# The query projection of a fused attention kernel: float32r parts replaced by scaled float16 parts

## The chip, the cores and the metric

The kernel runs on one core of a Trainium2 chip. The metric is the device time of one execution in microseconds; the number to predict is its median over a few runs. One execution is profiled as well, and all rows below come from that one.

## What is computed

The reference runs two layers over 2 x 2048 tokens of width 512. Each layer is a cross attention to a context of 77 tokens and a feed-forward part (the first a mixture of 16 experts behind a further attention over the batch, the second a tree of gated nodes). The change lies in the first cross attention, of 16 heads of 32 dimensions, and there in its first line:

```python
def _L0_xattn_ref(encoded, decoded, Wq, bq, Wk, bk, Wv, bv, gamma, beta):
    q = decoded @ Wq.T + bq
    k = encoded @ Wk.T + bk
    v = encoded @ Wv.T + bv
    ...
    attn = jax.nn.softmax(qk, axis=-1)
    z = jnp.einsum('bhqk,bhkd->bhqd', attn, v)
    x = z + decoded
    ...
x = x + _L0_xattn_ref(ctx_1024, _layernorm(x, axis=-1), ...)
```

`decoded` is the layer norm of the rows x: 4096 rows of 512, times a 512 x 512 weight matrix.

## The kernel before

The program is written engine by engine, each with its own instruction list in program order; semaphores carry the order between them. The attention comes first, then routing, experts, the second cross attention and the tree.

The attention works on one half of the tokens at a time (16 tiles of 128 rows, held in `X`). For each half it first runs the query projection in four rounds of four tiles (`queries(b, g)` in the lists of PE, ScalarE, VectorE and GpSimd). Only then come scores, softmax and values (`chunk`). The second half's tiles are loaded by SyncE once GpSimd has written the first half's results.

One round of the query projection goes like this. VectorE computes the moments of four tiles, GpSimd their inverse deviations, VectorE writes the normalized rows into `a_z` (line 1409). PE transposes the four tiles with an identity into the four banks of `psS` (line 364). Per tile, ScalarE copies the transposed rows into `a_hT_hi` (line 1095), rounded to the type of the parts, and VectorE writes the rest, `psS` minus the rounded value, into `a_hT_lo` (line 1472). Then PE runs `product3` for each of four output blocks and four input blocks: three matmuls, high weight by high rows, low by high, high by low (lines 369 to 371), 128x128 weights against 512 columns, 48 in a round, into `psP`. ScalarE adds the bias and writes each block of `qT` (line 1099). VectorE's moments and normalization of the next group run under the matmuls; the next transposes stand behind the 48 matmuls in PE's list.

The weights are split the same way once, in the setup: `wq_hi` by ScalarE (line 1090), `wq_lo` by VectorE (line 1449). Before the change all four parts are float32r tiles of 4 bytes an element. The later stages of the kernel split into float16 parts already, with rows scaled by `ROW_SCALE` (16) and weights by `WEIGHT_SCALE` (256), and undo it by `UNSCALE` where they leave PSUM; the routing's row split is at lines 1168 and 1614 and its split of one weight matrix at lines 1149 and 1571.

Of the kernel before, what the change touches and what calls it, by code (L numbers as in the profile page):

```python
# [6 lines left out]
P = 128  # L7
DIM = 512
KC = DIM // P
# [7 lines left out]
HEADS, HEAD_DIM = 16, 32  # L17
# [20 lines left out]
ROW_SCALE, WEIGHT_SCALE = 16.0, 256.0  # L38
UNSCALE = 1.0 / (ROW_SCALE * WEIGHT_SCALE)
Q_SCALE, K_SCALE = 16.0, 16.0  # L40
# [27 lines left out]
def xattn_moe_tree(nc, I, out_d):  # L68

    f32, f32r, f16 = mybir.dt.float32, mybir.dt.float32r, mybir.dt.float16  # L70
    i32, u32 = mybir.dt.int32, mybir.dt.uint32
    ALU, ACT, AX = mybir.AluOpType, mybir.ActivationFunctionType, mybir.AxisListType.X
# [8 lines left out]
    def place(stack):  # L81
        return lambda name, shape, dt=f32: stack.enter_context(nc.sbuf_tensor(name, shape, dt))
# [4 lines left out]
    with ctx:  # L87
# [7 lines left out]
        sb = place(ctx)  # L95
# [21 lines left out]
        w_raw = w2_raw[:].rearrange("p f n -> p (f n)")[:, 0:KC * QKV].rearrange("p (c n) -> p c n", c=KC)  # L117
        psS = ctx.enter_context(nc.psum_tensor("psS", [P, 4, 512], f32))
        psP = ctx.enter_context(nc.psum_tensor("psP", [P, 4, 512], f32))
# [3 lines left out]
        sb = place(stack)  # L123
        X = sb("X", [P, HALF, DIM])
        inner = ExitStack()
        sb = place(inner)
        wq_hi, wq_lo = sb("wq_hi", [P, KC, DIM], f32r), sb("wq_lo", [P, KC, DIM], f32r)
        a_hT_hi, a_hT_lo = sb("a_hT_hi", [P, KC, 4 * P], f32r), sb("a_hT_lo", [P, KC, 4 * P], f32r)
        qT = sb("qT", [P, KC, SEQ])
        kbd_hi = sb("kbd_hi", [P, BATCH, KC, GROUP * CTX], f16)  # L130
        kbd_lo = sb("kbd_lo", [P, BATCH, KC, GROUP * CTX], f16)
# [2 lines left out]
        bq_col, bq_scaled, bk_col = sb("bq_col", [P, KC]), sb("bq_scaled", [P, KC]), sb("bk_col", [P, KC])  # L134
# [17 lines left out]
        sb = place(inner)  # L152
# [14 lines left out]
        sb = place(inner)  # L167
# [29 lines left out]
        sb = place(stack)  # L197
# [14 lines left out]
        sb = place(stack)  # L212
# [16 lines left out]
        sb = place(inner)  # L229
# [15 lines left out]
        sb = place(stack)  # L245
# [32 lines left out]
        sb = place(stack)  # L278
# [8 lines left out]
        sb = place(stack)  # L287
# [32 lines left out]
        S = Semaphores()  # L320
# [52 lines left out]
        with nc.Block() as block:  # L373
# [712 lines left out]
            def act_attention(act):  # L1086
                act.wait_ge(S["pT_clear"], 1)
                act.wait_ge(S["bq_scaled"], 1)
                act.wait_ge(S["w_raw"], 16)
                nc.scalar.copy(wq_hi[:], w_raw[:, :, 0:DIM]).then_inc(S["w_hi"], 1)  # L1090

                def queries(b, g):
                    for m in range(4):
                        act.wait_ge(S["a_hT"], 4 * g + (b * HALF + m + 1))
                        nc.scalar.copy(a_hT_hi[:, :, m * P:(m + 1) * P], psS[:, m, :].rearrange("p (c n) -> p c n", c=KC)).then_inc(S["a_hhi"], 1)
                    for o in range(KC):
                        act.wait_ge(S["a_q"], 4 * g + (b * HALF + o + 1))
                        at = qT[:, o, :].rearrange("p (j q) -> p q j", j=HEADS)[:, bass.ds(g * 32, 32), :]
                        nc.scalar.activation(at, psP[:, o, :].rearrange("p (q j) -> p q j", j=HEADS), ACT.Identity, bias=bq_scaled[:, o:o + 1], scale=Q_SCALE).then_inc(S["a_qT"], 1)

                def query_high(b, o, q):
                    flat = qT[:].rearrange("p c n -> p (c n)")
                    act.wait_ge(S["a_qT"], (b + 1) * HALF)
                    nc.scalar.copy(a_qs_hi[q][:], flat[:, bass.ds(o * SEQ + q * SEG, SEG)]).then_inc(S["a_qs_hi"], 1)

                def exps(b, o, q):
                    act.wait_ge(S["a_mx"], 4 * o + (b * HALF + q + 1))
                    last = nc.scalar.activation(a_p[q % 2][:], a_p[q % 2][:], ACT.Exp, scale=1.0 / (Q_SCALE * K_SCALE))
                    last.then_inc(S["a_p"], 1)

                def weights_back(b, o, q):
                    n = 4 * o + (b * HALF + q + 1)
                    for half in range(2):
                        act.wait_ge(S["a_pT"], 2 * n - 1 + half)
                        k = slice(half * 8, half * 8 + 8)
                        nc.scalar.copy(a_pT[0:CTX, k, :], pT[:, k, :]).then_inc(S["a_pTc"], 1)  # L1116

                for b in range(BATCH):
                    with act.Fori(0, QUADS) as g:
                        queries(b, g)  # L1120
                    for q in range(4):
                        query_high(b, 0, q)
                    exps(b, 0, 0)

                    def chunk(o, final):
                        for q in range(4):
                            weights_back(b, o, q)
                            if q < 3:
                                exps(b, o, q + 1)
                            elif not final:  # L1130
                                exps(b, o + 1, 0)
                            if not final:
                                query_high(b, o + 1, q)

                    chunk(0, False)
                    if b:
                        act_routing_weights(act)
                    with act.Fori(0, KC - 2) as o:
                        chunk(o + 1, False)
                    chunk(KC - 1, True)  # L1140

            def act_routing_weights(act):
                act.wait_ge(S["b_w1s"], 1)
                act.wait_ge(S["w_raw"], 32)
                for c in range(KC):
                    last = nc.scalar.activation(wqkv_hi[:, c, :], w_raw[:, c, 0:QKV], ACT.Identity, scale=w1_scaled[:, c:c + 1])
                last.then_inc(S["w_hi"], 1)
                act.wait_ge(S["wproj_raw"], 16)
                nc.scalar.activation(wproj_hi[:], wk_raw, ACT.Copy, scale=WEIGHT_SCALE).then_inc(S["w_hi"], 1)
# [258 lines left out]
            def dve_normalize(dst, src, mean, rstd):  # L1408
                return nc.vector.tensor_scalar(dst, src, mean, rstd, ALU.subtract, ALU.mult)

            def dve_attention(dve, steps):
# [18 lines left out]
                for part in (0, 1):  # L1430
                    for j in range(GROUP):
                        r = slice(j * HEAD_DIM, (j + 1) * HEAD_DIM)
                        for b in range(BATCH):
                            src = kT[r, :, b * CTX:(b + 1) * CTX]
                            at = (r, b, slice(None), slice(j * CTX, (j + 1) * CTX))
# [10 lines left out]
                    steps.did(nc.vector.tensor_copy(v_all[0:CTX, b, :, 0:HEAD_DIM], v_guarded[b].rearrange("p (h d) -> p h d", h=HEADS)))  # L1446
                steps.settle()
                dve.wait_ge(S["w_hi"], 1)
                nc.vector.tensor_tensor(wq_lo[:], w_raw[:, :, 0:DIM], wq_hi[:].bitcast(f32), ALU.subtract).then_inc(S["w_split"], 1)
                steps.did(nc.vector.memset(a_mx[0][:], 0.0))  # L1450
                nc.vector.memset(a_mx[1][:], 0.0).then_inc(S["kv_ready"], 1)
                nc.vector.memset(wait_sink[:], 0.0).then_inc(S["a_zfree"], 2)
# [3 lines left out]
                def queries(b, g):  # L1456
                    for m in range(4):
                        steps.did(nc.vector.bn_stats(a_st[:, m, :], X[:, 4 * g + m, :]))
                    steps.settle()
                    nc.vector.memset(wait_sink[:], 0.0)  # L1460
                    for m in range(4):
                        last = nc.vector.bn_aggr(a_mv[:, m, :], a_st[:, m, :])
                    last.then_inc(S["a_var"], 4)
                    dve.wait_ge(S["a_rstd"], 4 * g + (b * HALF + 4))
                    for m in range(4):
                        t = 4 * g + m
                        last = dve_normalize(a_z[:, m, :], X[:, t, :], a_mv[:, m, 0:1], a_norm[:, t:t + 1] if isinstance(t, int) else a_norm[:, bass.ds(t, 1)])
                    last.then_inc(S["a_h"], 4)
                    for m in range(4):
                        dve.wait_ge(S["a_hhi"], 4 * g + (b * HALF + m + 1))  # L1470
                        at = (slice(None), slice(None), slice(m * P, (m + 1) * P))
                        nc.vector.tensor_tensor(a_hT_lo[at], psS[:, m, :].rearrange("p (c n) -> p c n", c=KC), a_hT_hi[at].bitcast(f32), ALU.subtract).then_inc(S["a_hlo"], 1)

                def maxima(b, o, q):

# [44 lines left out]
                for b in range(BATCH):  # L1520
                    for g in range(QUADS - 1):
                        dve.wait_ge(S[f"tiles_in{g}"], 16 * (b + 1))
                    with dve.Fori(0, QUADS - 1) as g:
                        steps.loop(g, 4)
                        queries(b, g)
# [767 lines left out]
            @block.scalar  # L2293
            def _(act):
                act_attention(act)
                act_routing(act)
                act_experts(act)
                act_crossing(act)
                act_tree(act)

            @block.vector
            def _(dve):
                dve_steps = Steps(dve, S["dve_step"])
                dve_attention(dve, dve_steps)
                dve_routing(dve, dve_steps)
                dve_experts(dve)
                dve_crossing(dve, dve_steps)
                dve_tree(dve, dve_steps)
# [122 lines left out]
```

## Time and profile before

| | us |
|---|---|
| median of three runs | 2897.78 |
| lowest and highest of them | 2891.97, 2898.26 |
| the profiled execution's own time | 2904.15 |
| its span, first to last instruction | 2902.1 |

The span is what the profile divides: instructions, engines and clock lie in it. The execution's own time is 2.05 us longer than its span. PE is TensorE's matmuls, PEld its weight loads, DVE is VectorE, ACT ScalarE, POOL GpSimd, SP SyncE. The granted clock is TensorE's, 1.00 for 2.4 GHz and 0.50 for 1.2 GHz.

### The profile page before, as it was taken

The page shows a single profiled execution, that of the slowest core. Times are in us where ns is not written, and L with a number is a line of the kernel's source. Part 1 is how long each engine was busy: PE and PEld are TensorE (multiplying, and loading weights), DVE is VectorE, ACT ScalarE, POOL GpSimd, SP SyncE. Part 2 cuts the span into 40 slices and gives each one's busy share as a digit, 9 for nine tenths or more (in the row PEclk, how much of TensorE's full clock was granted, in tenths as well). Part 3 has the DMA queues.
Part 4 walks back from the last instruction along what each step waited for, and adds up shares of the span by engine and source line. Part 5 has one row for each costly group of instructions (what it writes and reads, how often), then busy time and mean ns, then how long its engine had stood idle before and what let it go on. Part 6 is the DMA issues. An engine that isn't in the chain of part 4 may idle for free. (4 is left out here: it accounts for less than half of the span.)

```text
span 2902.1 us, 37177 instructions
## 1 busy us (share of the span) xinstructions
PE 2527.4 (87%) x13866; PEld 1535.6 (53%) x13866; DVE 1372.5 (47%) x2472; ACT 940.4 (32%) x1366; POOL 661.1 (23%) x739
## 2 busy tenths in 40 slices
PE   4896888557784699999999999979869999999999
PEld 3685677345553456556556566655324444444444
DVE  4366356356775344444444444244574434444443
ACT  1342333333221334434434434053232222222222
POOL 0145225445343222222222222110220000000000
PEclk8897878667786799999999999989989999999999
DMA  4002000122111434334433443231340000000000
GB/s 152 0 15 73 32 13 0 58 73 88 44 40 48 174 98 138 117 98 136 127 94 129 123 104 95 80 117 69 138 155 1 29 30 30 1 30 30 29 15 15
DMA packets 75392, 206.02 MB, mean 71 GB/s; under 512 B 16284, under 2 KB 16668, under 8 KB 69147
## 3 DMA queue, kind: packets, MB, share of 16 engines
q1 hardware_dynamic: 55322, 168.87, 15.9%
q0 software_dynamic: 19968, 35.77, 6.0%
q8 instruction: 68, 1.11, 0.2%
q14 instruction: 34, 0.27, 0.0%
HBM read 152.07 MB, written 58.87 MB: 73 GB/s over the span
## 5 line engine op out<-in xcount | busy, mean ns | idle before, releaser
L369 PE MATMUL psP<-m_xT_hi,w_hi 128*128 128x320 f16 x1024 | 306.9, 300 | 1.6 <-DVE m_xT_lo L1758 1.6
L370 PE MATMUL psP<-m_xT_hi,w_lo 128*128 128x320 f16 x1024 | 306.9, 300 | 0.0
L371 PE MATMUL psP<-m_xT_lo,w_hi 128*128 128x320 f16 x1024 | 306.9, 300 | 0.0
L1378 ACT ACTIVATE e_act<-psP,bin_col 128x512 f32<-128x512 f32 x128 | 88.0, 688 | 502.9 <-DVE e_dec L2019 278.3
L369 PE MATMUL psS<-w_hi,m_hT_hi 128*128 128x512 f16 x640 | 242.6, 379 | 0.0
L370 PE MATMUL psS<-w_hi,m_hT_lo 128*128 128x512 f16 x640 | 242.6, 379 | 0.0
L371 PE MATMUL psS<-w_lo,m_hT_hi 128*128 128x512 f16 x640 | 242.6, 379 | 0.0
L1766 DVE SCALAR_TENSOR_TENSOR w_lo<-w_raw,w_hi 128x512 f16<-128x512 f32 x128 | 88.6, 692 | 264.9 <-ACT w_hi L1256 264.9
L369 PE MATMUL psP<-e_xT_hi,win_hi 128*128 128x512 f16 x512 | 196.1, 383 | 6.3 <-issue 6.0
L1245 ACT ACTIVATE m_act<-psP 128x640 f32<-128x640 f32 x128 | 90.1, 704 | 340.1 <-PE psP L371 340.1
L369 PE MATMUL psS<-wout_hi,e_mT_hi 128*128 128x512 f16 x512 | 194.8, 380 | 4.9 <-DVE e_mT_lo L2028 4.9
L370 PE MATMUL psP<-e_xT_hi,win_lo 128*128 128x512 f16 x512 | 196.0, 383 | 0.0
L371 PE MATMUL psP<-e_xT_lo,win_hi 128*128 128x512 f16 x512 | 195.6, 382 | 0.0
L370 PE MATMUL psS<-wout_hi,e_mT_lo 128*128 128x512 f16 x512 | 194.8, 380 | 0.0
L371 PE MATMUL psS<-wout_lo,e_mT_hi 128*128 128x512 f16 x512 | 194.6, 380 | 0.0
L2024 DVE SCALAR_TENSOR_TENSOR e_m<-psP,path_full,e_act 128x512 f32<-128x512 f32 x128 | 95.7, 747 | 172.1 <-PE psP L1050 172.1
L1789 DVE TENSOR_SCALAR m_y<-psS,m_slot 128x512 f32<-128x512 f32 x80 | 60.1, 751 | 224.6 <-PE psS L371 224.6
L2074 POOL TENSOR_TENSOR e_rs<-e_mv,eps_col 128x4 f32<-128x4 f32 x8 | 4.0, 500 | 598.2 <-DVE e_mv L1812 598.2
L666 PE MATMUL psP<-v_all,a_pT 128*128 (+1 forms) x1024 | 127.8, 287 | 12.5 <-ACT a_pT L1116 12.2
L2220 POOL DMA_INDIRECT resid<-m_y,m_slot x80 | 125.9, 1573 | 38.2 <-POOL pool_sink L2219 34.9
L666 PEld LDWEIGHTS psP<-v_all,a_pT 128*128 128x128 f32 x1024 | 124.1, 202 | 19.8 <-ACT a_pT L1116 11.0
L369 PEld LDWEIGHTS psP<-m_xT_hi,w_hi 128*128 128x128 f16 x1024 | 100.4, 98 | 42.3 <-issue 2.0
(390 smaller groups left out, 5165.2 us busy)
## 6 DMA issues: line engine op xcount, KB each, us to landing
w_raw<-in_L_ffn_moe_w_dram SPq DMA_DIRECT2D x32, 2048.0 KB, 7.9
d_X<-resid SPq DMA_DIRECT2D x16, 1024.0 KB, 5.7
X<-in_x_dram SPq DMA_DIRECT2D x8, 1024.0 KB, 12.4
ln2rows<-b_l SPq DMA_DIRECT2D x32, 256.0 KB, 2.0
resid<-X SPq DMA_DIRECT2D x32, 256.0 KB, 2.6
x<-d_X SPq DMA_DIRECT2D x32, 256.0 KB, 2.0
e_x<-x SPq DMA_DIRECT2D x8, 1024.0 KB, 5.4
out_dram<-e_x SPq DMA_DIRECT2D x8, 1024.0 KB, 4.2
```

The source lines that it names most:

```text
L369: pe.matmul(out, lhs_hi, rhs_hi, start=first, stop=False)
L370: pe.matmul(out, lhs_lo, rhs_hi, start=False, stop=False)
L371: return pe.matmul(out, lhs_hi, rhs_lo, start=False, stop=last)
L666: last = pe.matmul(z_half(half)[:, (k % 8) * VPAD:(k % 8 + 1) * VPAD], a_pT[:, k, :], v_all[:, order[b], h, :], start=True, stop=True)
L1245: nc.scalar.activation(m_act[f % 2][:].rearrange("p (h n) -> p h n", h=2), bankH(f % 2), ACT.Gelu_apprx_tanh, scale=UNSCALE).then_inc(S["m ...
L1378: nc.scalar.activation(e_act[c % 2][:], bankU(c), ACT.Silu, bias=bin_col[:, c:c + 1], scale=UNSCALE).then_inc(S["e_act"], 1)
L1766: nc.vector.scalar_tensor_tensor(w2_lo[:, f, :], w2_raw[:, f, :], WEIGHT_SCALE, w2_hi[:, f, :], ALU.mult, ALU.subtract).then_inc(S["m_w2lo ...
L1789: nc.vector.tensor_scalar(m_y[:, t, :], psS[:, 2 + t % 2, :], m_slot[:, t, 1:2].bitcast(f32), UNSCALE, ALU.mult, ALU.mult).then_inc(S["m_y ...
L2024: nc.vector.scalar_tensor_tensor(e_m[c % 2][:], bankM, path_full[:, c % 2:c % 2 + 1], e_act[c % 2][:], ALU.is_equal, ALU.mult).then_inc(S[ ...
L2074: steps.did(nc.gpsimd.tensor_tensor(ve, var, eps_col[:].broadcast_to(shape), ALU.add))
L2220: pool.indirect_dma_start(resid_d, bass.IndirectOffsetOnAxis(m_slot[:, t, 0:1], 0), m_y[:, t, :], None, bounds_check=TOKENS - 1, oob_is_er ...
```

## The change

The two weight parts and the two row parts become float16 tiles. ScalarE's copies turn into scaled activations, VectorE's subtractions into one operation that scales the source and subtracts the high part, and the scale is taken out where the query is written. A reservation of 16 KB (`routing_weights_place`) takes the space that the smaller tiles leave, so that all later tiles keep their places. The transposes and the matmuls' shapes, number and order stay.

```diff
-        wq_hi, wq_lo = sb("wq_hi", [P, KC, DIM], f32r), sb("wq_lo", [P, KC, DIM], f32r)
-        a_hT_hi, a_hT_lo = sb("a_hT_hi", [P, KC, 4 * P], f32r), sb("a_hT_lo", [P, KC, 4 * P], f32r)
+        wq_hi, wq_lo = sb("wq_hi", [P, KC, DIM], f16), sb("wq_lo", [P, KC, DIM], f16)
+        a_hT_hi, a_hT_lo = sb("a_hT_hi", [P, KC, 4 * P], f16), sb("a_hT_lo", [P, KC, 4 * P], f16)
+        sb("routing_weights_place", [P, 4096])
...
-                nc.scalar.copy(wq_hi[:], w_raw[:, :, 0:DIM]).then_inc(S["w_hi"], 1)
+                nc.scalar.activation(wq_hi[:], w_raw[:, :, 0:DIM], ACT.Copy, scale=WEIGHT_SCALE).then_inc(S["w_hi"], 1)
...
-                        nc.scalar.copy(a_hT_hi[:, :, m * P:(m + 1) * P], psS[:, m, :].rearrange("p (c n) -> p c n", c=KC)).then_inc(S["a_hhi"], 1)
+                        nc.scalar.activation(a_hT_hi[:, :, m * P:(m + 1) * P], psS[:, m, :].rearrange("p (c n) -> p c n", c=KC), ACT.Copy, scale=ROW_SCALE).then_inc(S["a_hhi"], 1)
...
-                        nc.scalar.activation(at, psP[:, o, :].rearrange("p (q j) -> p q j", j=HEADS), ACT.Identity, bias=bq_scaled[:, o:o + 1], scale=Q_SCALE).then_inc(S["a_qT"], 1)
+                        nc.scalar.activation(at, psP[:, o, :].rearrange("p (q j) -> p q j", j=HEADS), ACT.Identity, bias=bq_scaled[:, o:o + 1], scale=Q_SCALE * UNSCALE).then_inc(S["a_qT"], 1)
...
-                nc.vector.tensor_tensor(wq_lo[:], w_raw[:, :, 0:DIM], wq_hi[:].bitcast(f32), ALU.subtract).then_inc(S["w_split"], 1)
+                nc.vector.scalar_tensor_tensor(wq_lo[:], w_raw[:, :, 0:DIM], WEIGHT_SCALE, wq_hi[:], ALU.mult, ALU.subtract).then_inc(S["w_split"], 1)
...
-                        nc.vector.tensor_tensor(a_hT_lo[at], psS[:, m, :].rearrange("p (c n) -> p c n", c=KC), a_hT_hi[at].bitcast(f32), ALU.subtract).then_inc(S["a_hlo"], 1)
+                        nc.vector.scalar_tensor_tensor(a_hT_lo[at], psS[:, m, :].rearrange("p (c n) -> p c n", c=KC), ROW_SCALE, a_hT_hi[at], ALU.mult, ALU.subtract).then_inc(S["a_hlo"], 1)
```

## Rows read from the trace of the kernel before

**Rows 1.** The page: an engine's busy time, and the granted clock in 40 slices.

```profile
PE 2527.4 (87%) x13866; PEld 1535.6 (53%) x13866; DVE 1372.5 (47%) x2472; ACT 940.4 (32%) x1366; POOL 661.1 (23%) x739
...
PEclk8897878667786799999999999989989999999999
```

**Rows 2.** Windows by stage: length, busy us (instructions) by engine, clock, DMA share, GB/s.

```profile
53.30:121.10 67.80, 57.98 (x256) 47.78 (x256) 24.26 (x56) 25.88 (x32) 3.62 (x6) 0.90 0.02 6
...
290.40:360.10 69.70, 59.84 (x256) 49.11 (x256) 24.23 (x55) 25.99 (x32) 13.41 (x14) 0.86 0.09 30
...
530.00:985.00 455.00, 287.61 (x1621) 199.66 (x1620) 261.91 (x692) 124.38 (x227) 183.72 (x226) 0.73 0.20 71
```

**Rows 3.** Timeline, first run of the stage: start, us, instruction, idle before and its releaser.

```profile
54.53 0.59 ACT L1095 CAST a_hT_hi<-psS 128x512 fp32r<-128x512 f32 x1 [31.30 <-PE psS L364]
...
61.95 0.39 PE L369 MATMUL psP<-a_hT_hi,wq_hi 128*128 128x512 f32 x1
61.96 0.19 PEld L370 LDWEIGHTS psP<-a_hT_hi,wq_lo 128*128 128x128 f32 x1
...
69.21 0.39 PE L371 MATMUL psP<-a_hT_lo,wq_hi 128*128 128x512 f32 x1
...
69.44 1.91 PE L364 MATMUL psS<-ident,a_z 128*128 128x128 f32 x16
...
73.97 0.76 PE L369 MATMUL psP<-a_hT_hi,wq_hi 128*128 128x512 f32 x1 [2.62 <-DVE a_hT_lo L1472]
...
74.53 0.63 PE L370 MATMUL psP<-a_hT_hi,wq_lo 128*128 128x512 f32 x1
...
74.96 0.63 PE L371 MATMUL psP<-a_hT_lo,wq_hi 128*128 128x512 f32 x1
```

**Rows 4.** Windows around the clock's falls (columns as in rows 2).

```profile
70.40:73.70 3.30, 0.95 (x9) 0.71 (x7) 2.36 (x4) 2.37 (x5) 0.00 (x0) 1.00 0.00 0
73.80:77.10 3.30, 3.13 (x8) 2.48 (x9) 2.78 (x10) 0.00 (x0) 0.23 (x2) 0.50 0.00 0
77.20:80.60 3.40, 3.40 (x17) 2.80 (x16) 1.92 (x4) 1.20 (x1) 0.88 (x1) 1.00 0.00 0
...
90.90:94.20 3.30, 3.22 (x8) 2.57 (x9) 2.69 (x9) 0.00 (x0) 0.32 (x2) 0.50 0.00 0
...
971.50:974.80 3.30, 3.27 (x13) 1.91 (x14) 0.00 (x0) 0.36 (x1) 0.00 (x0) 0.50 0.00 0
```

**Rows 5.** Groups by shape to 620 us: busy us, mean ns, idle before, releasers.

```profile
L1472 DVE TENSOR_TENSOR a_hT_lo<-psS,a_hT_hi 128x512 fp32r<-128x512 f32 x32 | 20.4, 686 | 50.8 <-ACT a_hT_hi L1095 50.8
...
L1095 ACT CAST a_hT_hi<-psS 128x512 fp32r<-128x512 f32 x32 | 17.2, 601 | 57.5 <-PE psS L364 57.3
...
L1614 DVE SCALAR_TENSOR_TENSOR b_lT_lo<-psS,b_lT_hi 128x512 f16<-128x512 f32 x9 | 6.1, 686 | 3.1 <-ACT b_lT_hi L1168 3.0
...
L1168 ACT ACTIVATE b_lT_hi<-psS 128x512 f16<-128x512 f32 x9 | 5.2, 593 | 18.4 <-PE psS L364 18.4
...
L1090 ACT ACT_TABLE_LOAD x1 | 1.3, 1283 | 20.0 <-DMA w_raw<-in_L_xattn_Wq_dram 20.0
```

**Rows 6.** Timeline of the experts at full clock: first and last of 24 matmuls, a load.

```profile
1000.11 0.38 PE L369 MATMUL psS<-w_hi,m_hT_hi 128*128 128x512 f16 x1
...
1005.08 0.38 PE L371 MATMUL psS<-w_lo,m_hT_hi 128*128 128x512 f16 x1
...
1000.11 0.10 PEld L370 LDWEIGHTS psS<-w_hi,m_hT_lo 128*128 128x128 f16 x1
```

**Rows 7.** Timeline of the experts' first matmuls: first and last of ten, 320 columns.

```profile
972.03 0.47 PE L371 MATMUL psP<-m_xT_lo,w_hi 128*128 128x320 f16 x1
...
974.43 0.47 PE L371 MATMUL psP<-m_xT_lo,w_hi 128*128 128x320 f16 x1
```

**Rows 8.** Timeline of PE: a later round's start, the second half's first transposes.

```profile
90.98 0.77 PE L369 MATMUL psP<-a_hT_hi,wq_hi 128*128 128x512 f32 x1 [2.63 <-DVE a_hT_lo L1472]
...
290.42 3.67 PE L364 MATMUL psS<-ident,a_z 128*128 128x128 f32 x16 [20.62 <-DVE a_z L1409]
```

## The prediction

> **What bounds the kernel now.** I read the page first. TensorE is busy for 87% of the span, and its granted clock dips in the first third, where the attention and the routing lie [rows 1]. Then I read the stages. The change touches the query projection alone, which runs twice: 67.8 us from 53.3 and 69.7 us from 290.4; in both, PE is busy for six sevenths of the stretch and neither VectorE nor ScalarE for half of it [rows 2]. So 137.5 us of 2902 are open to the change, and what it wins there it wins only where PE is what the round waits for.
>
> The timeline of one round shows that it is a single chain [rows 3]. A round is one group of four tiles. The last of its 48 matmuls starts at 69.21. Behind it, from 69.44, stand the 16 transposes of the next group, 1.91 us. ScalarE rounds each transposed tile, VectorE takes the rest, and at 73.97 PE starts the next 48, released by VectorE's rest after 2.62 us of idling. So 4.5 us lie between the end of one stream and the start of the next, filled by PE's own transposes and the two engines behind them. Nothing overlaps: a matmul that starts sooner brings the next round forward by as much.
>
> The third thing to see is the clock [rows 4]. Between 70.4 and 73.7, while PE ends its transposes and idles, the clock is still full; from about 73.75 to 77.15 it is half; then full until the next round's gap. It falls again by 90.9, with the next round, and the same stands in the other five rounds that begin after a gap or a long wait: each of these seven runs 8 of its 48 matmuls at half clock, and only the first round of all runs wholly at full.
>
> After the stage everything waits for it in order: the scores need all 16 query writes, and the second half's tiles are loaded behind the first half's results. SyncE sends its next constants when the last query matmul is done. I found no transfer whose landing time is fixed apart from this chain, so the gain should reach the end.
>
> **The change, step by step.**
>
> *The rounding on ScalarE.* 32 casts of a transposed tile from PSUM, 601 ns each, become scaled Copies into float16. The routing does exactly this with the same shape, at 593 ns [rows 5]. Cost 0: the rows differ by 8 ns, and with eight rounds that is under 0.1 us. The one cast of the weights changes in the same way, in the setup. A Copy might need a table: the only table load of the first 620 us stands ahead of that very cast, at line 1090, and the scaled Copy of the routing's weights (line 1149), which runs in the second half of the attention, brings none [rows 5]. I take 0; a second load there would be 1.28 us, hidden in the 31.3 us for which ScalarE then waits until the first transposes [rows 3, 5].
>
> *The rests on VectorE.* 32 subtractions of 686 ns become scalar_tensor_tensor operations, which the routing runs at 686 ns with the same shapes and types [rows 5]. Cost 0; the one of the weights changes likewise. The float16 input and output don't shorten it there, where one operand is float32 in PSUM, so the 4.5 us between streams stay.
>
> *The query write.* Only its scale constant changes. The reserved 16 KB puts every later tile where it was. No transfer, no wait and no instruction is added or removed.
>
> *The matmuls.* 384 of 128x512 change type, with their weight loads. Float32r at full clock: from the start at 61.95 to the start at 69.21 are 32 steps, 7.26 us, so 226.9 ns a step [rows 3]. Float16 with the same shape and the same three-part order, in the experts at full clock: 1000.11 to 1005.08 is 23 steps, 4.97 us, so 216.1 ns [rows 6]. The difference is 10.8 ns. The weight load falls from 0.19 to 0.10 us; it is hidden in both cases, and I suspect it of the 10.8 ns, but I don't need to know. At half clock float32r steps by 0.43 us (74.53 to 74.96) [rows 3]. The trace has no float16 step of 512 columns at half clock; with 320 columns it is 2.40 us over 9 steps, 266.7 ns, at a granted clock of 0.50 [rows 4, 7], and an estimate by columns gives 427 ns for 512. So at half clock I take 0 (between 5 ns lost and 5 ns won a step: 0.3 us in all).
>
> First round: 47 steps at full clock x 10.8 ns = 0.51 us. The other seven: 8 of 48 matmuls at half clock [rows 4], so 39 steps x 10.8 ns = 0.42 us each, 2.95 us together. The sum is 3.46 us. The profiled execution took 2904.15 us (its span and 2.05 us around it), so it would take 2900.7; the median of the runs is 6.4 us lower, and the same subtraction gives 2894.3.
>
> A rule speaks against this. The Trainium skill, "TensorE: Matmul & The Clock Gate", in its section on the weight-path modes, says that the array takes one element per cell and cycle whatever its width, and that a weight load scales with columns, not bytes. By that the sum would be 0 and the time 2897.8. The trace differs in both halves: 226.9 against 216.1 ns a step, 0.19 against 0.10 us a load. The same section says that a faster weight load is used for 128 columns of any type but float32, and with that half the trace agrees.
>
> **What I can't size: the clock.** One low stretch holds 8 matmuls; at full clock they would take 8 x 216 ns = 1.73 us instead of 3.4, so it costs 1.7 us, half of the whole gain. The rounds now start 17.0 us apart and so do the falls. A round shorter by 0.4 us meets the next fall, if it comes when it came, at another point: with more matmuls under it, with the transposes under it, or not at all. That can happen in later stages too, where the clock averages 0.73 in the routing [rows 2]. The runs of the unchanged kernel lie 6.3 us apart; half of that is my bound for this shuffle elsewhere.
>
> **Rivals.**
>
> 1. *The low clock eats it.* If the rounds after a gap keep their 17.0 us because two more matmuls each fall under the low clock (2 x 0.21 = 0.42 us), only the first round of each half gains: 0.51 + 0.42 = 0.9 us, 2896.9. For it: start and fall lie within 0.3 us of each other in both rounds shown (73.97 and 90.98 against 73.75 and 90.85) [rows 3, 4, 8], as if held together. Against it: that they coincide doesn't show which holds which.
>
> 2. *The low clock is missed.* If two to four of the seven rounds lose their low stretch, 1.7 us each are won besides: 6.9 to 10.3 us, 2887.5 to 2890.9. For it: the gap is only 2.6 us of true idleness behind transposes [rows 3]. Against it: none of the seven escaped.
>
> 3. *The low clock doubles: slower.* The fall comes ahead of the transposes and lasts over them and on. The transposes at half clock took 3.67 us at 290.42, against 1.91 us at 69.44 [rows 3, 8], 1.8 us more; and another stretch of 8 matmuls costs 1.7. That is 3.4 to 3.5 us for a round so hit. Two rounds turn the gain of 3.5 into a loss of 3.4; from three on it is 6.8 us, beyond what can be told from no change: 2904.6. Against it: transposes at half clock stand only behind long waits, 20.6 us at 290.42.
>
> 4. *No faster step,* because what holds float32r to 226.9 ns isn't the type but this stage (its operands' reads, its PSUM writes): 2897.8. Against it: the expert matmuls write PSUM in the same way and alternate their weights in the same way.
>
> The Trainium skill, on the same page under "HAM oscillation — how this bites in real kernels", says that a loop which waits once a round can start every round at the low clock; the trace agrees, with seven rounds of seven.
>
> **How the numbers follow.** Forecast (2 to 5 us won) 0.40; rival 1 0.25; rival 2 0.22; rival 3 0.06; rival 4 0.07. The measurement tells no change from a change of 0.2%, 5.8 us, which is more than the forecast itself. Faster by over 5.8 us: nearly all of rival 2 and a tail of the forecast with 3 us of shuffle, 0.25. Slower by over 5.8 us: rival 3 and a rest, 0.09. Within: 0.66. The predicted time is 2894.3; the range goes from four missed stretches (2887.5) to no gain with 3.2 us of shuffle against it (2901.0).
>
> **What would show it.** The step between starts of matmuls writing `psP` from `a_hT` falls from 227 to 216 ns at full clock and stays near 425 at half; weight loads take 0.10 us; the casts and subtractions stay within 10 ns; the gap from the last matmul to the next round's first stays at 4.5 to 4.8 us; the first run of the stage shortens by 1.8 us and the second by 1.7. I am wrong if the step doesn't move, if a round holds no low stretch or two, or if VectorE's float16 rest takes another time than the routing's.

## The result and the profile after

The changed kernel takes 2887.64 us (median of 10 runs, 2883.54 to 2889.45); the kernel before, measured again beside it, 2898.02 (10 runs, 2891.96 to 2917.98). The ratio is 0.9953, with a 95% interval of 0.9932 to 0.9974: 0.5% faster, where no change that can be told was the likeliest forecast. The profiled execution took 2887.62 us with a span of 2885.5, that is 16.5 us less than the profiled one of before; this pair lies further apart than the medians.

All line numbers behind the reservation are one higher. The page, as [rows 1] had it:

```profile
PE 2511.5 (87%) x13866; PEld 1487.3 (52%) x13866; DVE 1372.1 (48%) x2472; ACT 938.7 (33%) x1366; POOL 661.7 (23%) x739
...
PEclk8987989767885899999999999979989999999999
```

The instructions by the tile `a_hT_hi` (min/median/max ns, first and last start):

```profile
L370 PEld LDWEIGHTS psP<-a_hT_hi,wq_hi x128: 95/98/152, 56.7 to 348.2; 128*128 128x128 f16 x128
L370 PE MATMUL psP<-a_hT_hi,wq_hi x128: 376/379/634, 56.7 to 348.5; 128*128 128x512 f16 x128
...
L1096 ACT ACTIVATE a_hT_hi<-psS x32: 580/598/633, 52.7 to 335.3; 128x512 f16<-128x512 f32 x32
L1473 DVE SCALAR_TENSOR_TENSOR a_hT_lo<-psS,a_hT_hi x32: 678/680/693, 53.3 to 336.2; 128x512 f16<-128x512 f32 x32
```

ScalarE and VectorE take what they took [rows 5], the weight load half [rows 3]. The timeline of PE in the first run of the stage, to set beside [rows 3]:

```profile
69.06 1.91 PE L365 MATMUL psS<-ident,a_z 128*128 128x128 f32 x16
...
73.60 0.38 PE L370 MATMUL psP<-a_hT_hi,wq_hi 128*128 128x512 f16 x1 [2.63 <-DVE a_hT_lo L1473]
...
90.18 0.38 PE L370 MATMUL psP<-a_hT_hi,wq_hi 128*128 128x512 f16 x1 [2.63 <-DVE a_hT_lo L1473]
...
106.76 0.38 PE L370 MATMUL psP<-a_hT_hi,wq_hi 128*128 128x512 f16 x1 [2.62 <-DVE a_hT_lo L1473]
...
116.90 0.38 PE L372 MATMUL psP<-a_hT_lo,wq_hi 128*128 128x512 f16 x1
```

The last round shown has 47 steps in 10.14 us, 215.8 ns each, and none at half clock. The gap from 69.06 to 73.60 is 4.5 us as before. Rounds with a low stretch now start 16.6 us apart (73.60, 90.18, 106.76), where they were 17.0 [rows 3, 8]. The windows around the gaps show what became of the falls [rows 4] (length, then PE, PEld, DVE, ACT, POOL busy, granted clock):

```profile
71.10:74.30 3.20, 0.70 (x4) 0.37 (x5) 3.20 (x6) 1.29 (x3) 0.00 (x0) 1.00 0.00 0
74.50:77.80 3.30, 3.30 (x9) 1.18 (x8) 1.71 (x8) 0.00 (x0) 1.21 (x2) 0.50 0.00 0
91.60:94.80 3.20, 3.20 (x9) 1.03 (x7) 1.67 (x9) 0.47 (x1) 1.20 (x2) 0.50 0.00 0
...
105.20:108.50 3.30, 1.74 (x9) 0.83 (x10) 1.41 (x3) 0.36 (x1) 0.00 (x0) 1.00 0.00 0
108.60:115.30 6.70, 6.70 (x33) 3.01 (x31) 0.00 (x0) 2.77 (x3) 0.00 (x0) 1.00 0.00 0
...
320.20:323.60 3.40, 1.43 (x7) 0.71 (x8) 3.40 (x7) 0.76 (x2) 0.00 (x0) 1.00 0.00 0
323.70:333.80 10.10, 10.10 (x54) 5.31 (x53) 2.99 (x11) 4.38 (x5) 1.21 (x2) 1.00 0.00 0
```

The fall follows the start of the stream by about 0.8 us in the second round and by 1.3 us in the third; in the fourth there is none, nor in the third of the second half. So two of the seven rounds that begin after a gap or a long wait escaped. The first round of all, which ran wholly at full clock before, had 10 matmuls at half clock this time: the low clock from before the stage lasted 4 us into it, to 60.8. The larger part of the gain lies behind the stage, in the first four score tiles. The last query write and the fifth exponential bound them, in both halves; first before, then after:

```profile
120.86 1.12 ACT L1099 ACTIVATE qT<-psP,bq_scaled 128x512 f32 x1 [1.54 <-PE psP L371]
...
161.90 1.23 ACT L1108 ACTIVATE a_p<-a_p 128x1232 f32<-128x1232 f32 x1 [0.16 <-DVE a_p L1480]
...
359.78 1.12 ACT L1099 ACTIVATE qT<-psP,bq_scaled 128x512 f32 x1 [1.54 <-PE psP L371]
...
403.97 1.23 ACT L1108 ACTIVATE a_p<-a_p 128x1232 f32<-128x1232 f32 x1 [0.16 <-DVE a_p L1480]
```

```profile
117.41 1.12 ACT L1100 ACTIVATE qT<-psP,bq_scaled 128x512 f32 x1 [1.45 <-PE psP L372]
...
155.41 1.24 ACT L1109 ACTIVATE a_p<-a_p 128x1232 f32<-128x1232 f32 x1
...
349.40 1.12 ACT L1100 ACTIVATE qT<-psP,bq_scaled 128x512 f32 x1 [1.46 <-PE psP L372]
...
387.39 1.24 ACT L1109 ACTIVATE a_p<-a_p 128x1232 f32<-128x1232 f32 x1
```

41.0 and 44.2 us became 38.0 and 38.0. The windows of these stretches, and the low ones of the first half in them, say why, before and after:

```profile
120.86:161.90 41.04, 34.09 (x229) 29.03 (x230) 18.21 (x22) 17.41 (x20) 7.95 (x7) 0.79 0.00 1
359.78:403.97 44.19, 37.38 (x229) 31.57 (x230) 18.21 (x22) 17.36 (x20) 7.95 (x7) 0.73 0.09 26
...
125.00:135.10 10.10, 6.78 (x30) 4.74 (x29) 4.97 (x4) 1.65 (x2) 2.19 (x2) 0.50 0.00 0
...
138.70:145.30 6.60, 6.60 (x31) 5.44 (x31) 2.38 (x4) 0.08 (x1) 1.06 (x1) 0.50 0.01 2
```

```profile
117.41:155.41 38.00, 30.54 (x227) 26.06 (x227) 18.20 (x22) 17.30 (x21) 7.95 (x7) 0.91 0.00 1
349.40:387.39 37.99, 30.54 (x227) 26.21 (x227) 18.20 (x22) 17.20 (x21) 7.96 (x7) 0.91 0.12 30
...
125.70:129.00 3.30, 3.30 (x14) 2.12 (x14) 0.12 (x1) 0.79 (x1) 0.00 (x0) 0.50 0.00 0
...
149.60:152.90 3.30, 3.30 (x15) 2.33 (x14) 1.06 (x3) 0.00 (x0) 0.07 (x1) 0.50 0.02 5
```

VectorE, ScalarE and GpSimd do the same work in the same time; the mean granted clock rose from 0.79 and 0.73 to 0.91. Some 17 us at half clock became 6.8 us in the first half, and 24 us became 6.8 us in the second. The 16.5 us of the profiled pair are then:

| from | to | before | after | difference |
|---|---|---|---|---|
| start | first matmul of the stage | 58.43 | 56.71 | -1.7 |
| that | last query write, first half | 62.4 | 60.7 | -1.7 |
| that | fifth exponential | 41.0 | 38.0 | -3.0 |
| that | first matmul, second half | 133.7 | 133.2 | -0.5 |
| that | last query write, second half | 64.2 | 60.8 | -3.4 |
| that | fifth exponential | 44.2 | 38.0 | -6.2 |
| that | the end | 2498.1 | 2498.1 | 0.0 |

The first line is the setup, which no step of the change shortens; a second profile of the kernel before (below) began its stage at 56.05, a second one of the changed kernel at 57.36, so these 1.7 us are not the change's.

### The profile page after: what moved, and what is told of

Read it like the earlier page. It is cut to its first block and busy times, and to the rows that moved or that the text cites. A ratio compares the mean times of both kernels' runs of the same rounds, so it can differ in the third digit from the quotient of the medians.

```text
span 2885.5 us, 37177 instructions
## 1 busy us (share of the span) xinstructions
PE 2511.5 (87%) x13866; PEld 1487.3 (52%) x13866; DVE 1372.1 (48%) x2472; ACT 938.7 (33%) x1366; POOL 661.7 (23%) x739
## 3 DMA queue, kind: packets, MB, share of 16 engines
q1 hardware_dynamic: 55322, 168.87, 16.1%
## 5 line engine op out<-in xcount | busy, mean ns | idle before, releaser
L2221 POOL DMA_INDIRECT resid<-m_y,m_slot x80 | 125.9, 1574 | 38.2 <-POOL pool_sink L2220 35.2
L2220 POOL TENSOR_TENSOR pool_sink<-eps_col 128x1 f32<-128x1 f32 x80 | 29.1, 364 | 409.2 <-DVE m_y L1790 409.2
## 6 DMA issues: line engine op xcount, KB each, us to landing
X<-in_x_dram SPq DMA_DIRECT2D x8, 1024.0 KB, 11.4
```

The source lines that it names most:

```text
L2220: nc.gpsimd.tensor_tensor(pool_sink[:, 1:2], eps_col[:], eps_col[:], ALU.add).then_inc(S["m_sunk"], 1)
L2221: pool.indirect_dma_start(resid_d, bass.IndirectOffsetOnAxis(m_slot[:, t, 0:1], 0), m_y[:, t, :], None, bounds_check=TOKENS - 1, oob_is_er ...
```

## Experiments

The theory formed on this: each round's fall of the clock comes behind the idle gap, at its own time, and not with the stream; rounds of the kernel before were 17.0 us with their low stretch, just the distance of the falls, and so stayed in step. The shorter rounds of the changed kernel drift out of step; some gaps bring no fall, and the score tiles behind the stage meet the clock otherwise. The rivals: the type itself wins, by its steps alone or by something else; or the profile was luck.

**Both kernels again.** No edit.

> The kernel before, unchanged, for a second profile of it. If the low stretches of the clock are held to the rounds by the rounds' length (clock theory), the seven rounds after a gap or a long wait start 17.0 to 17.1 us apart again, each with 8 matmuls at half clock, and the first four score tiles of each half take 41 and 44 us from the last query write as in the first profile. If the changed kernel's gain was the luck of one profile (rival), the number of rounds with a low stretch, and the first score tiles' time, change by several us here.

> The changed kernel, unchanged, for its time and a second profile. Clock theory: two of the seven rounds again hold no low stretch (5 low, 2 without, or the like), and the first four score tiles again take about 38 us, 3 to 6 us less than before; 2884 to 2890 us. Rival (luck of one profile): the places change freely, and the time comes nearer to the 2894 that the matmul steps alone give.

Before: 2900.74 us, one run. Every one of its seven rounds behind a gap or a long wait had a low stretch again, and the first score tiles took 40.8 and 44.3 us. After: 2886.48 us, ratio 0.9949 (0.9931 to 0.9966); again two rounds of seven had none, and the score tiles took 38.2 us in both halves. In the second half it was the last round that escaped, and not the third as in the first profile. So the number of escapes isn't the luck of one profile, though the place is not fixed.

**Idle time added to the gap.**

```diff
+                        if m == 3:
+                            nc.vector.memset(spare[:, 0:512], 0.0)
                         nc.vector.scalar_tensor_tensor(a_hT_lo[at], ...
```

> The changed kernel with one memset of 512 columns more on VectorE in every round, ahead of the last rest: the gap between two streams grows by 0.45 to 0.5 us, about what the faster steps saved, and the matmuls stay float16. Clock theory: rounds with a low stretch are 17.0 us again, all seven have it, the first score tiles fall back to 41 us and more; the gain all but goes, 2895 to 2899 us. Rival (the steps and types make the gain, the clock's places don't matter): 8 rounds x 0.46 us = 3.7 us lost of the 10.4, 2891 us.

It took 2898.54 us, ratio 0.9988 (0.9974 to 1.0001): 3.9 us of added delay cost 12 us against the 2886.48 of the changed kernel. All eight rounds of the profile have a low stretch, and they start 17.07 us apart (74.64, 91.71, 108.78).

```profile
74.64 0.38 PE L370 MATMUL psP<-a_hT_hi,wq_hi 128*128 128x512 f16 x1 [3.12 <-DVE a_hT_lo L1475]
...
91.71 0.38 PE L370 MATMUL psP<-a_hT_hi,wq_hi 128*128 128x512 f16 x1 [3.12 <-DVE a_hT_lo L1475]
```

The same edit in the kernel before (with another spare tile), and twice in the changed kernel:

> The kernel before with one such memset in each gap. If its rounds are slow because 17.0 us keeps them in step with the falls, 0.5 us more takes them out of step as well: a round with a low stretch is 17.5 us, some rounds lose it, and the time is no longer than before or shorter, 2890 to 2900 us against 2900. Rival (the delay costs its length): 8 x 0.49 = 3.9 us more, 2904 us.

> The changed kernel with two memsets in each round's gap, 0.97 us, where one took 2898.5 us and held the rounds at 17.07 us. If that length of round, and not the delay, cost the time, a round with a low stretch is now 17.5 us, no longer in step with the falls: some rounds lose the low stretch or part of it, and the time stays below 2898 in spite of 3.9 us more delay. Rival (the delay costs its length): 2902 us.

2901.51 us (ratio 0.9997, 0.9984 to 1.0009) and 2901.54 us (0.9997, 0.9986 to 1.0008). Rounds 17.6 us long are not in step, and still no round lost its low stretch whole. I had expected some to; the delay cost its length in the changed kernel (3.0 us against one memset) and nothing measurable in the one before. The changed kernel's time is the rival's 2902. So being out of step isn't enough, and the first experiment had changed two things at once, the round and the idle time in it, 2.63 us against 3.12 and 3.65.

The run with two memsets shows one thing of the theory plainly. Its streams start at 75.97, 93.58 and 111.08, 17.6 and 17.5 us apart, but its low stretches keep their own distance of 17.1 us, so that the streams start ever later against them:

```profile
75.97 0.38 PE L370 MATMUL psP<-a_hT_hi,wq_hi 128*128 128x512 f16 x1 [3.65 <-DVE a_hT_lo L1476]
...
93.58 0.59 PE L370 MATMUL psP<-a_hT_hi,wq_hi 128*128 128x512 f16 x1 [3.66 <-DVE a_hT_lo L1476]
```

```profile
76.50:79.70 3.20, 3.20 (x9) 1.17 (x8) 2.07 (x8) 0.00 (x0) 0.84 (x2) 0.50 0.00 0
93.50:96.70 3.20, 3.12 (x8) 1.20 (x9) 2.68 (x9) 0.00 (x0) 0.22 (x2) 0.50 0.00 0
110.60:113.80 3.20, 2.72 (x7) 1.05 (x8) 0.34 (x1) 0.00 (x0) 0.00 (x0) 0.50 0.00 0
```

In the changed kernel, whose rounds are 16.6 us, the first two low stretches are 17.1 us apart as well (74.5 and 91.6 in the windows above).

**Idle time left as it was, the stream longer.** Three matmuls of no use at the head of the changed kernel's streams, two in the one before:

```diff
                     pe.wait_ge(S["a_hlo"], 4 * g + (b * HALF + 4))
+                    for k in range(3):
+                        pe.matmul(psP[:, 0, :], wq_hi[:, 0, 0:P], wq_lo[:, 0, :], start=True, stop=True)
```

> The changed kernel with three matmuls of no use at the head of each round's stream: the stream is 0.65 us longer, the idle gap is as short as before, and a round with a low stretch would be 17.2 us, as long as before the change. If the length of the round decides (rounds near 17.07 us stay in step with the falls), all seven rounds have their low stretch again and the first score tiles are slow: 2895 to 2900 us. If the length of the gap alone decides, one or two rounds escape as in the changed kernel, and only the 8 x 0.65 = 5.2 us are added: 2891 to 2892 us.

> The kernel before with two such matmuls, 0.45 us, at the head of each stream: 3.6 us more work for PE, the gap unchanged, a round with a low stretch 17.5 us and so out of step with the falls. If being in step is what made the kernel before slow, some rounds escape, as in the kernel with halved matmuls, and the kernel is faster for its added work: 2886 to 2895 us. Rival (only the gap's length, or only the work, counts): 2900 us as before, or 2904.

The changed kernel took 2898.35 us, ratio 0.9984 (0.9969 to 0.9998): all seven rounds have their low stretch, 17.07 us apart in the first half and 17.1 to 17.2 in the second, though PE idles as briefly as before; and the score tiles have the old picture, 41.4 and 41.3 us.

```profile
72.27 1.44 PE L638 MATMUL psP<-wq_lo,wq_hi 128*128 128x512 f16 x3 [2.63 <-DVE a_hT_lo L1475]
...
89.34 1.44 PE L638 MATMUL psP<-wq_lo,wq_hi 128*128 128x512 f16 x3 [2.63 <-DVE a_hT_lo L1475]
```

```profile
72.00:75.30 3.30, 3.03 (x8) 1.10 (x9) 2.88 (x10) 0.00 (x0) 0.20 (x1) 0.50 0.00 0
89.10:92.40 3.30, 3.06 (x8) 1.16 (x9) 2.85 (x10) 0.00 (x0) 0.20 (x1) 0.50 0.00 0
...
123.20:133.40 10.20, 6.88 (x30) 4.72 (x29) 4.76 (x4) 1.43 (x2) 2.37 (x3) 0.50 0.00 0
136.90:143.60 6.70, 6.70 (x31) 5.54 (x32) 2.07 (x4) 0.01 (x1) 1.16 (x1) 0.50 0.01 2
```

That is the decisive run: float16, the short gap, only the round as long as the old one, and the old clock is back. The 5.2 us of added work cost 11 to 12 us against the changed kernel's 2887.64 and 2886.48. The kernel before with its longer stream took 2895.00 us, ratio 0.9984 (0.9968 to 1.0000); its runs reach from 2887.45 to 2907.35, and in the profiled one of them (2905.11) two of seven rounds escaped. It points the same way, but its interval ends at no change.

**The gap filled.** Ten matmuls of no use where PE idles, in both kernels; then thirteen more in each of the two idle stretches around the first score tile (`idle_fill(n)` issues n of the same matmul), in both kernels:

```diff
+                    pe.wait_ge(S["a_hhi"], 4 * g + (b * HALF + 1))
+                    for k in range(10):
+                        pe.matmul(psP[:, 0, :], wq_hi[:, 0, 0:P], wq_lo[:, 0, :], start=True, stop=True)
                     pe.wait_ge(S["a_hhi"], 4 * g + (b * HALF + 4))
...
+                    pe.wait_ge(S["a_qT"], b * HALF + 13)
+                    idle_fill(13)
                     scores(b, 0, 0)
+                    idle_fill(13)
```

> The kernel before with float32r steps, and ten matmuls of no use (constant weights, into a bank that the round's first product overwrites) between the transposes and the real ones of every round, where PE idles. Clock theory: the clock stays full through the gaps, each round loses its low stretch (1.6 us x 7 = 11 us) and is 15.4 us; 2886 to 2889 us, as good as the changed kernel with no faster step. Rival (the type makes the gain): nothing won, 2898 us, or up to 0.2 us a round lost where the idle time doesn't hold all ten, 2900 us.

> The changed kernel with the same ten matmuls of no use in each gap. With the clock full in all rounds on both sides, what is left between this and the filled kernel before is the step alone: 8 rounds x 48 steps x 10.8 ns = 4.1 us in the two runs of the stage, so 2881 us where the filled kernel before took 2885.0. Clock theory: the stage gives 4.1 us exactly, and the time lies at 2879 to 2884 with what the first score tiles do. Rival (float16 wins by other means than the step, such as a shorter gap between streams): the gap or the rounds differ by more than the steps.

> The kernel before, float32r, with matmuls of no use in every gap of the query rounds and ahead of and behind the first score tile, as in the filled changed kernel that took 2868.3 us. With the same clock on both sides nothing but the step should be left: 384 x 10.8 ns = 4.1 us, so 2872.5 us. Rival (the type wins more than its step): 2876 us and above.

> As the run before it, with thirteen further matmuls of no use in each of the two idle stretches (3.3 us each) ahead of and behind the first score tile of each half. Clock theory: the first four score tiles of each half, 38 to 44 us by where the clock falls, lose the low stretches at their start, 1 to 4 us in a half, so 2875 to 2881 us, the best of all. Rival (the first score tiles are slow for another reason, such as GpSimd's part of the query split): no change against the run before it.

| | float32r | float16 |
|---|---|---|
| as it was | 2898.02 | 2887.64 |
| gaps filled | 2885.04 (0.9942, 0.9925 to 0.9959) | 2877.89 (0.9926, 0.9914 to 0.9938) |
| and around the first score tile | 2878.91 (0.9918, 0.9900 to 0.9937) | 2868.30 (0.9891, 0.9876 to 0.9906) |

(The ratios are to the kernel before on the same chip.) With the gaps filled no matmul of the stage's streams runs at half clock, and the kernel before gains as much without a faster step as the change gained with it. The stage, and the score tiles behind it, in the last of these kernels:

```profile
56.70:112.60 55.90, 55.00 (x276) 27.09 (x275) 21.39 (x51) 22.82 (x27) 3.62 (x6) 1.00 0.00 0
112.70:149.00 36.30, 34.29 (x267) 28.15 (x266) 18.62 (x24) 18.79 (x22) 7.96 (x7) 1.00 0.00 1
```

Its first score tiles take 34.9 us in both halves, against 38.0. Over all the profiles the time of these four tiles follows their mean granted clock: 34.9 us at 1.00, 36.7 at 0.95, 38.0 to 39.4 at 0.91 and 0.87, 39.4 to 41.2 at 0.83, 40.8 to 41.4 at 0.79, 41.8 at 0.76, 44.2 and 44.3 at 0.73, 46.9 at 0.67. This kernel is the fastest of the study, 1.1% below the one before, by doing more work.

The difference of type at a full clock on both sides is 0.65 us a round: 15.55 us from stream to stream in the filled kernel before (73.78 to 89.33), 14.90 in the changed one (71.59 to 86.49), first before, then after:

```profile
73.78 0.47 PE L369 MATMUL psP<-a_hT_hi,wq_hi 128*128 128x512 f32 x1
...
89.33 0.47 PE L369 MATMUL psP<-a_hT_hi,wq_hi 128*128 128x512 f32 x1
```

```profile
71.59 0.38 PE L370 MATMUL psP<-a_hT_hi,wq_hi 128*128 128x512 f16 x1 [0.28 <-DVE a_hT_lo L1476]
...
86.49 0.38 PE L370 MATMUL psP<-a_hT_hi,wq_hi 128*128 128x512 f16 x1 [0.28 <-DVE a_hT_lo L1476]
```

I had 0.51. The first step of a float32r stream takes 0.31 us, a float16 one no more than the others, which adds 0.09 a round. The other 47 steps differ by 11.4 ns each in these two profiles (227.2 against 215.8), which makes 0.54.

Both kernels with float16 came out below what was expected of them (2877.89 against 2879 to 2884, 2868.30 against 2875 to 2881), and the last one with float32r came out at 2878.91, where I had 2872.5 and its rival 2876 and above. So the whole times of the filled pairs differ by more than the 5 us of the rounds, by 7 and 11 us. In the profiles the score tiles fell differently under the clock again: 39.3 and 41.8 us with float32r against 38.2 with the gaps filled, 41.2 and 36.7 against 34.9 in the last pair. What fixed that is not settled, and a further gain of the type outside the stage isn't excluded by these times alone.

**The matmuls cut into halves.**

```diff
+                        for n in (slice(0, 2 * P), slice(2 * P, 4 * P)):
                             for c in range(KC):
...
-                            last = product3(pe, psP[:, o, :], wq_hi[at], wq_lo[at], a_hT_hi[:, c, :], a_hT_lo[:, c, :], c == 0, c == KC - 1)
+                                last = product3(pe, psP[:, o, n], wq_hi[at], wq_lo[at], a_hT_hi[:, c, n], a_hT_lo[:, c, n], c == 0, c == KC - 1)
```

> The kernel before with each float32r matmul of 512 columns cut into two of 256, each with its own weight load. If the weight load (0.19 us) holds the float32r step, the step stays near 0.2 us or more at 256 columns, the stage nearly doubles, and the time grows by about 70 to 85 us. If the columns hold it and float32r costs some 11 to 14 ns a matmul more than float16, the step is 0.12 us, and the time grows by 4 to 6 us.

> The changed kernel cut in the same way, for the comparison. The routing steps float16 at 256 columns by about 0.11 us in this trace, so both theories expect 0.11 us a step and no more than 2 us against the changed kernel, apart from what the clock does.

Before, in halves, PE's timeline and one weight load by tile:

```profile
102.59 0.28 PE L369 MATMUL psP<-a_hT_hi,wq_hi 128*128 128x256 f32 x1
...
103.55 0.28 PE L371 MATMUL psP<-a_hT_lo,wq_hi 128*128 128x256 f32 x1
```

```profile
L369 PEld LDWEIGHTS psP<-a_hT_hi,wq_hi x256: 186/192/331, 56.8 to 352.3; 128*128 128x128 f32 x128
```

Eight steps in 0.96 us, 120 ns, under weight loads of 192 ns each. So the weight load does not hold the step; float32r costs about 11 ns a matmul over float16 at 512 columns (227 against 216) and at 256 (120 against 109 in the changed kernel cut in the same way). The times were 2887.67 and 2889.23 us, one run each. The first was a surprise, as 4 to 6 us more had been expected: a round without a low stretch is 16.1 us from stream to stream (92.09 to 108.21) against 15.55 with whole matmuls, some 4.6 us of work more in eight rounds, and this one run is 12 us faster than the median of the kernel before on the same chip (2899.80). In its profile four of the seven rounds have no low stretch.

```profile
74.40:77.60 3.20, 2.99 (x14) 3.02 (x15) 2.82 (x10) 0.00 (x0) 0.20 (x1) 0.50 0.00 0
88.00:103.60 15.60, 12.97 (x110) 12.76 (x109) 7.16 (x17) 6.42 (x8) 1.21 (x2) 1.00 0.00 0
...
307.00:318.90 11.90, 11.44 (x95) 11.47 (x96) 4.98 (x14) 3.54 (x3) 1.21 (x2) 1.00 0.00 0
```

The changed kernel in halves kept the low stretch in six of seven rounds; its one run lies within the range of the changed kernel's. The profiles together, with the idle time ahead of the stream and the distance of the starts where a round has a low stretch:

| kernel | idle, us | round, us | rounds that escaped |
|---|---|---|---|
| before (two profiles) | 2.6 | 17.0 to 17.2 | 0 and 0 of 7 |
| changed (two profiles) | 2.6 | 16.6 | 2 and 2 of 7 |
| changed, stream longer | 2.6 | 17.1 to 17.2 | 0 of 7 |
| before, stream longer | 2.6 | 17.4 to 17.8 | 2 of 7 |
| before, in halves | 2.6 | 17.5 to 17.6 | 4 of 7 |
| changed, in halves | 2.6 | 16.7 | 1 of 7 |
| changed, one memset | 3.1 | 17.1 | 0 of 7 |
| before, one memset | 3.1 | 17.5 to 17.6 | 0 of 7 |
| changed, two memsets | 3.7 | 17.5 to 17.6 (one 18.6) | 0 of 7 |

So rounds escaped only where the idle gap was the short one and the round was out of step, and there in each of the four kernels. How many escape in a given kernel I could not foretell.

## Why the prediction was wrong

*The steps, casts and rests.* Right: 216 ns at full clock and 0.43 us at half, loads of 98 ns, casts and rests within 3 ns, the gap at 4.5 us, one table load. The sum of 3.5 us was a little short, since the longer first float32r step of each stream (visible at 73.97 to 74.53 in [rows 3]) had not been counted. The suspicion that the weight load made the 10.8 ns was wrong.

*The rule against the change.* The Trainium skill, "TensorE: Matmul & The Clock Gate", in the section on the weight-path modes, has the array take one element per cell and cycle whatever its width. The trace agrees for the columns: 256 more of them cost 107 ns in either type (227 less 120, 216 less 109). It differs by the 11 ns that each float32r matmul takes besides, and those were the change's own gain.

*The stage's length.* The first run was forecast 1.8 us shorter and is 1.7, but by luck and not by the working given: its first round had a low stretch that the first profile had not, and its last had none. The second run was forecast 1.7 us shorter and is 3.4, the steps and one missed stretch of 1.7.

*The clock, the step that failed.* The sum kept "8 of its 48 matmuls at half clock" in all seven rounds and called what else the clock might do a shuffle with a bound of 3.2 us. Both failed; two rounds held no low stretch, which was one of the prediction's own signs of being wrong. It was no shuffle. The old rounds were in step with the falls, as rival 1 had guessed from the 0.3 us between start and fall; but the changed round was too short to stay in step, so the hold was lost instead of eating the gain. Rival 2 came true at its low end, two rounds and 3.4 us, to which it gave 2890.9; that the median lies near its other end, 2887.5 for four rounds, is coincidence. The rest came from where I had put no term but that bound: 3.0 and 6.2 us in the first four score tiles of the profiled pair, more than the steps and the missed stretches together. They were slow before because of their time at half clock, and with the old round length put back into the changed kernel they were slow again, with the same 0.79 of mean clock. That the point at which the stage ends against the falls decides this is the likeliest reading, but not shown: in the second profile of the changed kernel the clock fell 4.4 us after the last query write, little later than in the kernel before (4.1 to 4.3 us), and yet the tiles took 38.2 us.

*The chances.* Rival 2, at 0.22, carried nearly all the chance of a gain beyond 0.2%. The rows for more were there: rounds and falls both 17.0 us apart, and at most 0.3 us between fall and start, less than the 0.42 us that the change would take out of a round. The doubling of rival 3 was seen in none of the two profiles of the changed kernel.

## What to carry to other kernels

Where TensorE's clock falls once a round, ask whether the round is just as long as the distance of the falls: then a small saving, or a small addition to the busy part, can free whole rounds, and its price or worth is not its own length but that of the low stretches, in the stage behind as well. An addition to the idle gap freed none here. Look for the idle gap that brings the fall and fill it with work of no use; here that was worth as much as the change itself, and more together with it.

## What the runs showed of the hardware that I had not expected

Matmuls of float32r with 256 columns stepped by 120 ns while each of their weight loads took 192 ns; in the records the loads of successive matmuls overlap. The first float32r matmul behind an idle gap was followed by the next after 0.31 us, one directly behind other matmuls after 0.23 us (the kernel before with its longer stream). And added work on TensorE made a kernel faster four times: by 0.6% and 0.8% in the filled kernels before (0.9942 and 0.9918), and in the filled changed kernels by 0.3% and 0.7% against the changed kernel itself (2877.89 and 2868.30 against 2887.64).
